# A feed-forward stage in two groups of four tiles instead of four groups of two, with the convolutions still by pairs

## What was changed

The down projection works on four tiles at once: 512 columns in each matmul, one bank for each of the four blocks of h, and one router for sixteen batches instead of eight. So there are two groups of four tiles. The convolutions stay by pairs, and are placed between the other products. The new order of TensorE starts the second half with the folded keys, the convolution of pair 0, the last two `y`, the convolution of pair 1, and then the `base` of tiles 0 and 1, ahead of the first `h`. The operands move to other buffers, each group's loops are unrolled, W_org is loaded and split earlier, and the orders of ScalarE and VectorE are rewritten to suit. The helpers `z_parts`, `h_parts` and `result` are cut into pieces (`z_with_ctx`: add the context; `z_transposes`; `lo_of_z`; `sum_z`; `scaled_h`; `lo_of_h`) that do the same operations for their tiles.

```diff
+WG = 4
+NW = NT // WG
+BW = WG * BT
+NWT = WG * P
...
-        z32 = mask_sb[:, 0:2, :].rearrange("p a b -> p (a b)").rearrange("p (q n) -> p q n", q=Q)
-        h32 = mask_sb[:, 2:4, :].rearrange("p a b -> p (a b)").rearrange("p (q n) -> p q n", q=Q)
-
-        def operand(t):
-            return t[:, 0:2, :].rearrange("p a b -> p (a b)").rearrange("p (q n) -> p q n", q=Q)
-
-        z_hi_sb, z_lo_sb, h_hi_sb, h_lo_sb = map(operand, (w1_hi, w1_lo, w2_hi, w2_lo))
-
-        main_hi, main_lo, edge = w1_hi[:, 2:4, :], w1_lo[:, 2:4, :], w2_hi[:, 2:4, :]
+        z32 = [mask_sb[:, 2 * v:2 * v + 2, :].rearrange("p a b -> p (a b)").rearrange("p (q n) -> p q n", q=Q) for v in range(2)]
+        h32 = mix_prod[:, :, :, :].rearrange("p t c k -> p (t c k)").rearrange("p (q n) -> p q n", q=Q)
+        z_hi_sb, z_lo_sb, h_hi_sb, h_lo_sb = w1_hi, w1_lo, s_hi, s_lo
+
+        main_hi, main_lo, edge = w2_hi[:, 0:2, :], w2_hi[:, 2:4, :], w2_lo[:, 0:2, :]
...
-        y_ps, out_ps = bank[0:2], bank[0:2]
-        z_ps = bank[2:4]
+        y_ps, out_ps = bank[0:2], (bank[6], bank[7], bank[0], bank[1])
+        z_ps = ((bank[2], bank[3]), (bank[4], bank[5]))
         last_ps = (bank[1], bank[2])
-        cond_ps, h_ps = bank[4:6], bank[4:6]
+        cond_ps, h_ps = bank[4:6], bank[2:6]
-        mlp_ps = router_ps = bank[6]
+        mlp_ps, router_ps = bank[6], bank[1]
...
             sp.dma_start(down_raw[:, :, :], lora_down).then_inc(down_in, 16)
+            sp.dma_start(ffn_raw[:, :, :], ffn_w).then_inc(ffn_in, 16)
             sp.dma_start(wq_sb[:, :], wq).then_inc(wq_in, 16)
             spill(0)
             spill(1)
             regroup(0)
-            sp.dma_start(ffn_raw[:, :, :], ffn_w).then_inc(ffn_in, 16)
-            spill(2)
-            spill(3)
-
-            sp.wait_ge(prep_hi, 3)
-            sp.wait_ge(prep_lo, 3)
-            regroup(1)
-            with sp.Fori(0, NG - 2) as g:
-                spill(g * TG + 2 * TG)
-                spill(g * TG + 2 * TG + 1)
-                sp.wait_ge(prep_hi, g * 3 + 6)
-                sp.wait_ge(prep_lo, g * 3 + 6)
-                regroup(g + 2)
-                store(g * TG)
-                store(g * TG + 1)
-            for t in range(NT - 2 * TG, NT - 1):
+            for g in range(1, NG):
+                spill(2 * g)
+                spill(2 * g + 1)
+                sp.wait_ge(prep_hi, 3 * g)
+                sp.wait_ge(prep_lo, 3 * g)
+                regroup(g)
+            for t in range(NT - 1):
...
+                    if t == 2:
+                        act.wait_ge(ffn_in, 16)
+                    for c in {2: (0,), 3: (1,), NT - 3: (2, 3)}.get(t, ()):
+                        nc.scalar.copy(ffn_hi[:, c, :], ffn_raw[:, c, :]).then_inc(ffn_hi_ok, 1)
...
             hi_of_cond(NT - 1)
-            hi_parts(ffn_raw, ffn_hi, ffn_in, ffn_hi_ok)
-            hi_of_z(0, False)
+            main_hi_part(1, True)
             gelu(NT - 2)
-            hi_parts(up_raw, up_hi, up_in, up_hi_ok, (0, 1))
+            edge_hi_parts()
+            hi_of_z(0)
             gelu(NT - 1)
+            hi_of_z(1)
+            hi_parts(up_raw, up_hi, up_in, up_hi_ok)
+            main_hi_part(2, True)
+            edge_hi_parts()
             router_exps(0)
-            main_hi_part(1, True)
+            hi_of_h(0)
+            main_hi_part(3, True)
             edge_hi_parts()
-            hi_parts(up_raw, up_hi, up_in, up_hi_ok, (2, 3))
-            hi_of_h(0, False)
-            with act.Fori(1, NG - 1) as g:
-                hi_of_z(g, True)
-                router_exps(g)
-                main_hi_part(g + 1, True)
-                edge_hi_parts()
-                hi_of_h(g, True)
-            hi_of_z(NG - 1, True)
-            router_exps(NG - 1)
-            hi_of_h(NG - 1, True)
+            hi_of_z(2)
+            hi_of_z(3)
+            router_exps(1)
+            hi_of_h(1)
...
-            z_parts(0, False)
             dve.wait_ge(keys_mm, 1)
             nc.vector.tensor_copy(folded_keys[:, :, :], keys_ps.rearrange("p (q e) -> p q e", q=Q)).then_inc(keys_ok, 1)
+            z_with_ctx(0)
+            main_lo_part(1, True)
+            edge_lo_parts(1)
             bias_y(NT - 2)
+            z_transposes(0)
             residual(NT - 2)
+            lo_of_z(0)
             bias_y(NT - 1)
             residual(NT - 1)
+            z_with_ctx(1)
+            z_transposes(1)
+            lo_of_z(1)
+            sum_z(0)
+            sum_z(1)
+            main_lo_part(2, True)
+            edge_lo_parts(2)
             router(0)
-            main_lo_part(1, True)
-            edge_lo_parts(1)
-            h_parts(0, False)
-            with dve.Fori(1, NG - 1) as g:
-                z_parts(g, True)
-                result(g - 1)
-                router(g)
-                main_lo_part(g + 1, True)
-                edge_lo_parts(g + 1)
-                h_parts(g, True)
-            z_parts(NG - 1, True)
-            result(NG - 2)
-            router(NG - 1)
-            h_parts(NG - 1, True)
+            h_parts(0)
+            z_with_ctx(2)
+            main_lo_part(3, True)
+            edge_lo_parts(3)
+            z_transposes(2)
+            result(0)
+            lo_of_z(2)
+            z_with_ctx(3)
+            z_transposes(3)
+            result(1)
+            lo_of_z(3)
+            sum_z(2)
+            sum_z(3)
+            result(2)
+            result(3)
+            router(1)
+            h_parts(1)
+            for t in range(WG, NT - 2):
+                result(t)
...
+            def conv(g):
-                    if bank_used:
-                        pe.wait_ge(z_ok, g * 2 - 1 + v)
+                    if g >= 2:
+                        pe.wait_ge(h_ok, g % 2 * 2 + v + 1)
...
+            def h(g):
 
                 for c in range(Q):
-                    if bank_used and c % 2 == 0:
-                        pe.wait_ge(h_ok, g * 2 - 1 + c // 2)
-                    dst = h_ps[c // 2][:, (c % 2) * NTG:(c % 2 + 1) * NTG]
+                    dst = h_ps[c][:, :]
                     cols = slice(c * P, (c + 1) * P)
                     for q in range(Q):
                         if c == 0 and q % 2 == 0:
-                            pe.wait_ge(z_hi, g * 2 + q // 2 + 1)
+                            pe.wait_ge(z_hi, g * 4 + q // 2 + 3)
                         pe.matmul(dst, down_hi[:, q, cols], z_hi_sb[:, q, :], start=q == 0, stop=False)
                         pe.matmul(dst, down_lo[:, q, cols], z_hi_sb[:, q, :], start=False, stop=False)
                     for q in range(Q):
                         if c == 0 and q % 2 == 0:
-                            pe.wait_ge(z_lo, g * 2 + q // 2 + 1)
+                            pe.wait_ge(z_lo, g * 4 + q // 2 + 3)
                         mm = pe.matmul(dst, down_hi[:, q, cols], z_lo_sb[:, q, :], start=False, stop=q == Q - 1)
-                    if c % 2:
-                        mm.then_inc(h_mm, 1)
+                    mm.then_inc(h_mm, 1)
                     if c == 1:
                         router_scores(g)
-
-            def coef_on_rows(g):
-                pe.wait_ge(coef_ok, g + 1)
-                mm = pe.matmul(coef_ps, coef[:, :, :].rearrange("b e r -> b (e r)"), cpart("eye")[:, 0:BG], start=True, stop=True)
-                mm.then_inc(coef_mm, 1)
-
-            def base(g, u, bank_used):
-                if bank_used:
-                    pe.wait_ge(out_ok, g * TG - TG + u + 1)
+                coef_on_rows(g)
...
             pe.wait_ge(wq_in, 16)
             for q in range(Q):
                 mm = pe.matmul(keys_ps[:, q * E:(q + 1) * E], wq_sb[:, q * P:(q + 1) * P], part("keys_t"), start=True, stop=True)
             mm.then_inc(keys_mm, 1)
+            pe.wait_ge(conv_w_ok, 2)
+            conv(0)
+            y(NT - 2)
+            y(NT - 1)
+            conv(1)
+            pe.wait_ge(ffn_ok, Q)
+            pe.wait_ge(keys_ok, 1)
+            base(0, 0)
+            base(0, 1)
             pe.wait_ge(down_ok, Q)
-            h(0, False)
-            pe.wait_ge(ffn_ok, Q)
-
-            pe.wait_ge(x1_ok, NT - 1)
-            base(0, 0, False)
-            coef_on_rows(0)
-            pe.wait_ge(x1_ok, NT)
-            base(0, 1, False)
-            conv(1, True)
+            h(0)
+            base(0, 2)
+            conv(2)
+            pe.wait_ge(coef_rows_ok, 1)
+            base(0, 3)
             pe.wait_ge(up_ok, Q)
-            delta(0)
-            with pe.Fori(1, NG - 1) as g:
-                h(g, True)
-                base(g, 0, True)
-                coef_on_rows(g)
-                base(g, 1, True)
-                conv(g + 1, True)
-                delta(g)
-            h(NG - 1, True)
-            last_base(0)
-            coef_on_rows(NG - 1)
-            last_base(1)
-            base(NG - 1, 0, True)
-            delta(NG - 1, tiles=1)
+            delta(0, 0)
+            conv(3)
+            for u in range(1, WG):
+                delta(0, u)
+            h(1)
```

(141 more changed lines are left out.)

35 lines of the change are left out of this document (17 added, 18 removed).

## What the kernel has to compute

```
def reference(x, cond_128, ...):                       # x is (32, 32, 512)
    x = x + attn(cond(x, cond_128, ...), w1, w2, b2, sparse_mask)
    return x + ffn(cond2(x, cond_128, ...), W_org, lora_down, lora_up, lora_keys, Wq)

# cond:  a small MLP gives a softmax over 8 kernels; a 1x1 mix of the 32 channels per batch, plus a bias
# attn:  attn = einsum('ds,td->st', w1, w2) * sparse_mask ; gelu(einsum('bds,st->bdt', x, attn) + b2)
# cond2: grouped 9-tap convolution along the 512 positions (4 groups of 8 channels) + context + bias
def ffn(x, W_org, lora_down, lora_up, lora_keys, Wq):
    base = einsum('bsi,oi->bso', x, W_org)
    q = einsum('bi,ki->bk', x.mean(axis=1), Wq)
    coeffs = softmax(einsum('bk,ek->be', q, lora_keys) / sqrt(128))      # 8 experts, one set per batch
    h = einsum('bsi,eir->bser', x, lora_down)                            # 8 experts x rank 64 = 512 columns
    return base + einsum('be,bser,ero->bso', coeffs, h, lora_up)
```

## Baseline

| what | value |
|---|---|
| median of 3 runs | 137.56 us (137.4 to 138.33) |
| the profiled execution's own time, and its span | 137.65 us, 135.8 us |
| TensorE matmul busy | 128.7 us (95%) |
| VectorE, ScalarE, GpSimd busy | 93.0, 50.2, 38.9 us |
| granted TensorE clock, mean | 0.999 |
| longest wait of TensorE in the second half | 0.4 us, for VectorE's low part of h (L708) |

### One profiled run, no edit

How to read it: one execution, slowest core, us unless ns; L and a number is a source line. 1 busy time by engine, 2 the same in 40 slices (tenths; PEclk the granted TensorE clock), 3 DMA queues, 4 the chain that set the end, 5 groups by cost and what they waited for, 6 DMA issues and landing times.

```text
span 135.8 us, 2122 instructions
## 1 busy us (share of the span) xinstructions
PE 128.7 (95%) x776; PEld 112.8 (83%) x776; DVE 93.0 (69%) x148; ACT 50.2 (37%) x84; POOL 38.9 (29%) x49
## 2 busy tenths in 40 slices
PE   7897998799999999999989999999999999999991
PEld 7774777688888988998878998898998888999891
DVE  0579968398778997966997945867865687716131
ACT  4368052255448493079803063303081303013000
POOL 4064799999630289052520000000000000000000
PEclk9999999999999999999999999999999999999999
DMA  4999998305589629900130077400040000210022
GB/s 154 292 358 364 396 394 328 119 7 77 77 234 281 107 75 341 202 9 0 35 119 0 0 201 113 135 20 0 0 154 0 0 0 0 90 69 0 0 77 78
DMA packets 23463, 16.66 MB, mean 123 GB/s; under 512 B 17536, under 2 KB 18208, under 8 KB 23072
## 3 DMA queue, kind: packets, MB, share of 16 engines
q1 hardware_dynamic: 22752, 14.85, 37.0%
q0 software_dynamic: 144, 1.05, 2.2%
q10 hardware_dynamic: 560, 0.66, 1.5%
HBM read 12.36 MB, written 4.20 MB: 122 GB/s over the span
## 4 chain that ended last, share of the span: by engine, by line
PE 79%; DMA 10%; DVE 3%; issue 2%; SPq 2%; ACT 0%; ACTq 0%; DVEq 0%
PE bank L759 17%; PE bank L760 16%; PE bank L761 16%; PE bank L904 6%; PE bank L905 6%; PE bank L909 6%; DMA agg_rows<-agg_t 5%; DMA w_raw<-in_attn_w2t 4%; PE bank L780 4%; PE bank L884 1%; PE bank L883 1%; PE bank L881 1%; PE bank L880 1%; SPq L230 1%; PE bank L879 1%
## 5 line engine op out<-in xcount | busy, mean ns | idle before, releaser
L904 PE MATMUL bank<-w_hi,down_hi 128*128 128x256 f32 x64 | 16.5, 290 | 0.0
L905 PE MATMUL bank<-w_hi,down_lo 128*128 128x256 f32 x64 | 16.0, 284 | 0.0
L759 PE MATMUL bank<-s_hi,cond_hi_sb 128*128 128x512 f32 x32 | 13.1, 411 | 1.5 <-DVE s_lo L602 0.9
L759 PE MATMUL bank<-up_hi,w_hi 128*128 128x512 f32 (+1 forms) x36 | 13.3, 369 | 0.4 <-DVE w_lo L708 0.4
L759 PE MATMUL bank<-ffn_hi,w_hi 128*128 128x512 f32 (+1 forms) x36 | 13.6, 377 | 0.0
L760 PE MATMUL bank<-ffn_lo,w_hi 128*128 128x512 f32 (+1 forms) x36 | 13.2, 368 | 0.0
L760 PE MATMUL bank<-up_lo,w_hi 128*128 128x512 f32 (+1 forms) x36 | 13.2, 367 | 0.0
L761 PE MATMUL bank<-ffn_hi,w_lo 128*128 128x512 f32 (+1 forms) x36 | 13.2, 367 | 0.0
L761 PE MATMUL bank<-up_hi,w_lo 128*128 128x512 f32 (+1 forms) x36 | 13.2, 366 | 0.0
L761 PE MATMUL bank<-s_hi,cond_lo_sb 128*128 128x512 f32 x32 | 12.5, 391 | 0.0
L760 PE MATMUL bank<-s_lo,cond_hi_sb 128*128 128x512 f32 x32 | 12.5, 391 | 0.0
(11 more groups left out here) (132 smaller groups left out, 303.8 us busy)
## 6 DMA issues: line engine op xcount, KB each, us to landing
x<-in_x SPq DMA_DIRECT2D x8, 256.0 KB, 8.3
spilled<-x SPq DMA_DIRECT2D x8, 256.0 KB, 6.2
main<-spilled SPq DMA_DIRECT2D x8, 256.0 KB, 2.8
out<-x SPq DMA_DIRECT2D x7, 256.0 KB, 2.1
w_raw<-in_attn_w SPq DMA_DIRECT2D x4, 256.0 KB, 5.0
mask_sb<-in_mask SPq DMA_DIRECT2D x2, 512.0 KB, 6.8
w_raw<-in_lora_down SPq DMA_DIRECT2D x1, 1024.0 KB, 9.0
w_raw<-in_ffn_w SPq DMA_DIRECT2D x1, 1024.0 KB, 7.4
```

The source lines that it names most:

```text
L759: pe.matmul(dst, lhs_hi, rhs_hi, start=first, stop=False)
L904: pe.matmul(dst, down_hi[:, q, cols], z_hi_sb[:, q, :], start=q == 0, stop=False)
L905: pe.matmul(dst, down_lo[:, q, cols], z_hi_sb[:, q, :], start=False, stop=False)
```

## Forecast, written ahead of the run

The prediction took TensorE to bound the second half, so the sum went by steps between matmul starts: 137.56 - 2.9 saved + 2.7 of new stall gives 137.4 us, no change, range 135.8 to 139.8 us.

## Timing with the edit

| | before | after |
|---|---|---|
| median | 137.55 us (137.4 to 138.33, 4 runs) | 143.07 us (142.59 to 143.29, 4 runs) |
| profiled execution, its span | 137.65 us, 135.8 us | 143.29 us, 141.2 us |
| TensorE matmul busy | 128.7 us, 776 matmuls | 128.9 us, 660 matmuls |
| mean granted TensorE clock | 0.999 | 0.976 |

What follows compares the result with a forecast made beforehand.

Steps and rivals of the forecast that it cites:

- Fewer steps and routers save 2.9 us: TensorE's second half: wider h matmuls save 1.1 us, two routers fewer 1.2 us, old wait and gap some 0.6 us.
- The convolution of pair 1 waits for a chain of high cast, low part, low edges, bias, gelu and edge casts: Right after the last y, TensorE's convolution needs ScalarE's edge casts, behind gelu and VectorE's bias; high cast starts at 50.7 us.
- the late read-back: Slower case ahead of pair 1's convolution: read-back lands at 53.5 us, stall 5.5 us, time 140.2 us; slower by over 1%: 0.30.
- That chain takes 7.1 us: VectorE and ScalarE before pair 1's convolution: 3.7 us to last low edge, 0.7 bias, 0.6 gelu, 2.1 edge casts.
- A stall of 2.7 us costs 2.7 us: TensorE between last y, ending near 55.1 us, and pair 1's convolution, starting at 57.8 us: 2.7 us added.
- The load of W_org out of the read-back's way is a gain: First half: the read-back, issued at 49.15 us before, may go somewhat earlier with this load moved; no size given.
- Everything later has slack: After pair 1's convolution no further wait was expected; nothing was added to the time for it.

Runs made afterwards that it cites:

- the edge casts first: The changed kernel with ScalarE's two edge casts of pair 1 ahead of the gelu of tile 6: 141.23 us, ratio 1.029 to the kernel before.
- both edits: The changed kernel with pair 1's edge casts ahead of the gelu and W_org's low parts made earlier on GpSimd: 139.32 us, ratio 1.0159 to before.

## Afterwards

### Why the prediction was wrong

The prediction was 137.4 us, no change, with a range up to 139.8 us; the changed kernel takes 143.07 us, 5.5 us more than before.

The main cause is the new place of the convolution of the second pair of tiles (pair 1). It stands right behind the last y, at the end of a chain through VectorE and ScalarE, and TensorE stood idle 4.7 us for it; then it ran at half clock, which cost 2.8 us more. Filling the wait with unused matmuls kept the clock full and took the stretch behind it, from this convolution to the first down projection h, from 10.75 to 7.96 us. Removing both links that made the chain long (the gelu ahead of the edge casts, and GpSimd's work beside VectorE's low part) took the wait to 0.05 us and the kernel to 139.3 us. The second cause is the load of W_org, moved ahead of the first spill: put early in the kernel before alone it cost 2.4 us, and held back in the kernel with both links removed (with the small load of wq queued behind it) it gave back 3.0 us. In the changed kernel's trace the parts are 4.8 us of wait and 2.8 us of half clock, 1.2 us in the first half, 3.2 us saved in the second and 0.3 us in the tail: 5.4 us of span.

Step by step:

- *Fewer steps and routers save 2.9 us.* Right, by trace: with the wait filled, and so at full clock, the second half took 74.7 us of TensorE against 77.9 us before, 3.2 us less.
- *The convolution of pair 1 waits for a chain of high cast, low part, low edges, bias, gelu and edge casts.* Right in every link and in its start: the high cast began at 51.07 us, predicted at 50.7, and it was released by the convolution of pair 0. The read-back had landed by then, so the late read-back, which the prediction named as the strongest way to a slower kernel, played no part.
- *That chain takes 7.1 us.* This is the step that failed first. It took 10.05 us, because the low part was priced at the 1.23 us that it takes with GpSimd idle. GpSimd was subtracting two operands in SBUF from 50.22 to 55.26 us, and VectorE's subtraction, with two operands in SBUF too, took 4.20 us and ended 1.1 us after it. With GpSimd's work moved away it took 1.22 us, while the load of lora_up went on.
  In the three traces where VectorE's subtraction fell into these four of GpSimd's it took 4.20, 4.20 and 4.48 us and each time ended 1.1 us after GpSimd's last one, about the time that it takes alone.
  "SBUF — State Buffer" in the Trainium skill, section "SBUF: two separate sides", says that VectorE and GpSimd share a pair of ports under an exclusive lock, which a VectorE instruction with two SBUF inputs needs against a GpSimd one that reads SBUF, and that the loser blocks. The times above fit a block and not a mere slowing. The block lasted over the ends of GpSimd's second and third instruction (four in 5.04 us, about 1.26 us each).
- *A stall of 2.7 us costs 2.7 us.* It was 4.8 us: the convolution started 3.3 us later than forecast, at 61.12 us, and the last y ended 1.2 us later, at 56.28 us. And no price was put on the clock. In the changed kernel the granted clock fell to half behind it (convolution matmuls step by 0.213 us instead of 0.120), 2.8 us more; behind a wait of 1.8 us it stayed full.
  "TensorE: Matmul & The Clock Gate" in the Trainium skill, Part 1, says that the clock follows how busy the array has been; by that rule the filled wait must keep it, and the trace agrees.
- *The load of W_org out of the read-back's way is a gain.* Only half of it was seen. The read-back was indeed issued 3.6 us earlier, at 45.54 us, and nothing came of it, as the high cast of its data waited for the convolution of pair 0. The cost was not looked for: the load now runs while ScalarE waits for a 4 KB store of the mix biases ahead of the last high part of the masked matrix. The store landed after 8.9 us instead of 7.3, TensorE's wait for the low part (s_lo) behind it grew from 0.9 to 2.4 us, and the stretch from the first `cond` to the end of the last y got 1.6 us longer (the half as a whole 1.2 us, as it came 0.4 us earlier to the first `cond`). In all eight traces the store landed 0.1 to 0.5 us behind the last 1 MB load issued ahead of it, and the last y ended 30.6 to 30.8 us behind the store, or 32.0 us where the clock fell in between. With the load early in the kernel before, the store landed 2.0 us later, at 26.43 us, and the execution took 2.0 us more; with the load held back it landed at 23.35 instead of 25.90 us, and 2.6 us came back.
  "DMA: Bandwidth & Descriptors" in the Trainium skill, section "Issuing engines are not separate DMA queues", says that DMAs of different issuing engines interleave on the same sixteen engines. The trace agrees: the store was issued by ScalarE and the loads by SyncE, and it landed just behind them.
- *Everything later has slack.* This held while the first wait lasted: in the changed kernel, and with its wait filled at full clock, TensorE had no later wait of note. It ended with the wait. With the wait at 1.8 or 0.05 us, the base of tile 0 waited 1.4 us for z's low part and the first h 0.6 to 0.7 us for a high part. These bases stand in front, so that TensorE has no other work while VectorE transposes; 2.4 of the 3.2 us saved go there, 2.1 of them by these two waits. With the chain shortened and the load held back the kernel took 136.34 us, 0.7% under before and not the 134.3 us of the saving alone.

What stays open: why TensorE's matmuls at about 5 to 10 us ran as at half clock in three of the eight traces (with the edge casts first, with the wait filled, and with both edits; their first `cond` came at 18.7 to 19.3 us, in the four others without half clock ahead of it at 17.6 to 18.4 us). The traces show that the store lands with the loads, not by what means the loads hold it up.

### What to carry to other kernels

When an order is changed so that a product stands right behind another with nothing between, write the chain of the helpers that feeds it, and price each link by a row in which the same neighbours are busy, GpSimd above all. A wait of TensorE can have a second price in the half clock behind it, here 2.8 us on top of 4.8. A large load moved earlier is not free: look which small transfer on the path it will run beside, and compare the moment at which that transfer lands, not only its time to landing. And a saving found by counting steps may have been bought with the work that used to cover the helpers: here 2.4 of 3.2 us went back into waits once the first wait was gone.

### What the runs showed of the hardware

VectorE's subtraction of two SBUF operands (128x1024) took 1.22 us alone and 4.20 us beside four GpSimd subtractions of 5.04 us together. VectorE's addition with one operand in PSUM, at 50.68 us beside the same GpSimd work, took 1.28 us for two instructions, as at 89.02 us with GpSimd idle.

The granted clock fell to half behind TensorE waits of 4.7, 4.0, 3.1 and 2.6 us, and not behind ones of 2.4 and 1.8 us; in the kernel before with the load early it fell at 15.2 us behind three shorter waits, the longest 1.2 us. In three traces matmuls of 512 columns ran as at half clock at about 5 to 10 us (two took 1.20 us instead of 0.71) while the granted clock read 1.00. Of the 12 runs of the kernel with the load held back, two had a mean clock of 0.987 and took 137.48 us; the ten at 0.999 or more took 135.99 to 136.87 us. Such a fall of the clock thus cost it about 1.3 us, as much as in two traces of other kernels, where the clock was at half for a while in the first half: the last y ended 32.0 instead of 30.7 us behind the landing of the small store on ScalarE's path.

A 4 KB store to memory took 7.0 to 10.5 us to land in these profiles, and landed each time 0.1 to 0.5 us behind the last 1 MB load that had been issued ahead of it.
